# A two-layer graph network on one core: first transposes by DMA, half a tap sum behind the messages, first exponential and mask moved up, norm shifts on GpSimd

## The edit

- x of graph 0 is loaded already transposed (`xT`), where it was loaded by nodes, transposed by TensorE and copied by VectorE. The load of `xT` of graph 1 moves behind the second graph's adjacency rows, and the load of x by nodes for graph 0 behind the small constants.
- TensorE does the first two row blocks of graph 0's aggregation ahead of graph 1's first products. One of six spare products goes. The second half of tap sum B3 moves behind the messages.
- The shift of both norms, -mean times rstd, is -mean on VectorE and a product on GpSimd right behind the power; before, VectorE waited for the power and did both at once.
- The half of the norm that VectorE does in the prologue comes ahead of the split of x1; GpSimd's tap sums A2 and B2 wait for that half, where they waited for the shift.
- In pair 0 the first exponential goes ahead of the high half of the first mixed signal, the first mask ahead of the last low halves of the weights, and the next pair's first `scale_in` ahead of the combinations.

```diff
@@ sync
-            load_nodes(0, 0, False)
+            load_first_features(0)
             sync.dma_start(first_weights[:], t["first_weights"]).then_inc(first_in, 16)
-            sync.dma_start(xT[1][:], t["xT"][1:2].rearrange("a p n -> p (a n)")).then_inc(xT_in, 16)
             load_edges(0, 0, False)
             for b in range(NB):
                 sync.dma_start(second_rows[b][:, 0:N], second[:, b]).then_inc(adjN_second[b], 16)
+            load_first_features(1)
...
             sync.dma_start(columns[:], t["columns"]).then_inc(columns_in, 16)
+            load_nodes(0, 0, False)
@@ tensor
-            transpose_x()
             first_layer_in(0)
+            first_layer_adj(0, 0, 2)
             first_layer_in(1)
-            first_layer_adj(0)
+            first_layer_adj(0, 2)
             first_layer_adj(1)
-            spare_products(6)
+            spare_products(5)
             transpose_x1(0, 0)
             tap_sum("B1")
-            tap_sum("B3")
+            tap_sum("B3", 0, 1)
             transpose_x1(0, 1)
...
             messages(0, 0, 1)
+            tap_sum("B3", 1)
             pair_loop(body)
@@ scalar, pair 0
+                    exps(0, 0, True)
                     mixed_hi(0, 0, True)
-                    exps(0, 0, True)
@@ vector, norm
                 nc.vector.tensor_scalar(rs[s][:], m[s][:, :, 1], EPS, None, ALU.add).then_inc(var_ok, 1)
-            def norm_shift(pair, s, m, rs, sh, rstd_ok, shift_ok):
-                dve.wait_ge(rstd_ok, after(pair, s))
-                nc.vector.scalar_tensor_tensor(sh[s][:], m[s][:, :, 0], -1.0, rs[s][:], ALU.mult, ALU.mult).then_inc(shift_ok, 1)
+                nc.vector.tensor_scalar(sh[s][:], m[s][:, :, 0], -1.0, None, ALU.mult).then_inc(minus_mean_ok, 1)
@@ vector, pair 0
+                    mask(0, 0)
                     weights_lo(up_to("A3"), CONV2_WEIGHTS)
-                    mask(0, 0)
+                    scale_in(1, 0)
                     combine_near(0, par, True)
                     combine_far(0, True)
@@ vector, prologue
-            dve.wait_ge(xT_mm, 1)
-            nc.vector.tensor_copy(xT[0][:], bank(CONV1_BANK)).then_inc(xT_ok, 1)
...
             weights_lo(0, CONV1_WEIGHTS)
+            small_weights_folded()
+            second_half_norm()
             x1_lo(0, 0, 0)
-            first_shift(0, 1)
-            second_half_norm()
-            small_weights_folded()
@@ gpsimd
+            def times_rstd(sh, rs, ready, own, done):
+                pool.wait_ge(*ready)
+                pool.wait_ge(*own)
+                nc.gpsimd.tensor_tensor(sh, sh, rs, ALU.mult).then_inc(done, 1)
             def first_rsqrt(pair, s):
-                rsqrt(rstd[s][:], rstd[s][:], (var_ok, after(pair, s)), rstd_ok)
+                n = after(pair, s)
+                rsqrt(rstd[s][:], rstd[s][:], (var_ok, n), rstd_ok)
+                times_rstd(shift[s][:], rstd[s][:], (minus_mean_ok, n), (rstd_ok, n), shift_ok)
...
             def tap_sums_a2_b2():
-                pool.wait_ge(shift_ok, 2)
+                pool.wait_ge(half_norm, 1)
```

More of the change, by code:

```diff
@@ L193, in gnn_kernel @@
         adjT_in = [sem(f"adjT_in{s}") for s in range(2)]
-        xT_in, xT_mm, xT_ok, half_norm = sem("xT_in"), sem("xT_mm"), sem("xT_ok"), sem("half_norm")
+        xT_in, half_norm = [sem(f"xT_in{s}") for s in range(2)], sem("half_norm")
         xN_in = [sem(f"xN_in{s}") for s in range(2)]
@@ L201, in gnn_kernel @@
             "deg_ok dinv_ok y_mm yd_ok l0_mm z_ok y0_ok").split())
-        mv_ok, var_ok, rstd_ok, shift_ok, x1N_ok = (sem(x) for x in "mv_ok var_ok rstd_ok shift_ok x1N_ok".split())
+        mv_ok, var_ok, minus_mean_ok, rstd_ok, shift_ok, x1N_ok = (sem(x) for x in "mv_ok var_ok minus_mean_ok rstd_ok shift_ok x1N_ok".split())
         x1_mm, x1T_ok, x1h_ok, x1l_ok, c1_mm, h_ok, msg_mm, mb_ok, msg_ok = (sem(x) for x in (
@@ L218, in gnn_kernel @@
             sem(x) for x in "end_hn end_in end_q1 end_q2 end_n end_minus end_y1_mm end_out_first end_out_second ident_ok".split())
-        mv1_ok, var1_ok, rstd1_ok, shift1_ok, out_ok = (sem(x) for x in "mv1_ok var1_ok rstd1_ok shift1_ok out_ok".split())
+        mv1_ok, var1_ok, minus_mean1_ok, rstd1_ok, shift1_ok, out_ok = (sem(x) for x in "mv1_ok var1_ok minus_mean1_ok rstd1_ok shift1_ok out_ok".split())
         def summed(k):
@@ L262, in _, with load_first_features @@
         def _(sync):
+            def load_first_features(s):
+                sync.dma_start(xT[s][:], t["xT"][s:s + 1].rearrange("a p n -> p (a n)")).then_inc(xT_in[s], 16)
             def load_nodes(pair, s, reuse):
@@ L346, in split3 @@
                 return nc.tensor.matmul(o, wl, parts[0], start=False, stop=stop)
[L348 to L352, removed]
             def first_layer_in(s):
[L356 to L359, removed]
+                pe.wait_ge(xT_in[s], 16)
                 for b in range(NB):
@@ L363, in first_layer_in, with first_layer_adj @@
                 mm.then_inc(y_mm, 1)
[L365 to L368, removed]
+            def first_layer_adj(s, start=0, stop=NB):
+                if start == 0:
+                    pe.wait_ge(yd_ok, s + 1)
+                    nc.tensor.matmul(bank(ADJ_BANK[s]), ident, yd[s][:].rearrange("p b d -> p (b d)"), start=True, stop=False)
+                for mb in range(start, stop):
                     pe.wait_ge(adjT_in[0] if s == 0 else adjT_second[mb], 16)
@@ L372, in first_layer_adj @@
                                               yd[s][:, mb, :], start=False, stop=mb == NB - 1 and nb == NB - 1)
-                mm.then_inc(l0_mm, 1)
+                if stop == NB:
+                    mm.then_inc(l0_mm, 1)
             def aggregate(pair, s):
@@ L898, in blocks, with norm @@
                 return x.rearrange("p (b d) -> p b d", b=NB)
-            def norm(pair, s, src, m, st, rs, mv_ok, var_ok):
+            def norm(pair, s, src, m, st, rs, sh, mv_ok, var_ok, minus_mean_ok):
                 for b in range(NB):
@@ L943, in first_layer_norm @@
                 dve.wait_ge(y0_ok, after(pair, s))
-                norm(pair, s, y0[s], mv, stats, rstd, mv_ok, var_ok)
+                norm(pair, s, y0[s], mv, stats, rstd, shift, mv_ok, var_ok, minus_mean_ok)
             def second_half_norm():
@@ L1115, in second_norm @@
                 dve.wait_ge(y1_mm, after(pair, s))
-                norm(pair, s, blocks(bank(Y1_BANK[s])), mv1, stats1, rstd1, mv1_ok, var1_ok)
+                norm(pair, s, blocks(bank(Y1_BANK[s])), mv1, stats1, rstd1, shift1, mv1_ok, var1_ok, minus_mean1_ok)
             def norm_first_stats():
@@ L1135, in norm_variance @@
                 nc.vector.tensor_scalar(rstd1[s][:], mv1[s][:, :, 1], EPS, None, ALU.add).then_inc(var1_ok, 1)
+                nc.vector.tensor_scalar(shift1[s][:], mv1[s][:, :, 0], -1.0, None, ALU.mult).then_inc(minus_mean1_ok, 1)
             def out_norm_end():
@@ L1157, in state_end @@
                 nc.vector.scalar_tensor_tensor(minus_new[1][:, h], tz[1][:, h], 1.0, nT[1][:, h], ALU.subtract, ALU.mult).then_inc(end_minus, 1)
[L1159 to L1163, removed]
             def body(pair, par, first=False, last=False):
@@ L1184, in body @@
                     second_norm(pair - 1, 1)
-                    second_shift(pair - 1, 0)
-                if not last:
+                if not first and not last:
                     scale_in(pair + 1, 0)
-                if not first:
-                    second_shift(pair - 1, 1)
                 combine_mixed(pair, 0)
@@ L1204, in body @@
                 if not last:
-                    first_shift(pair + 1, 0)
                     first_layer_out(pair + 1, 1)
@@ L1211, in body @@
                     x1_lo(pair + 1, 1 - par, 0)
-                    first_shift(pair + 1, 1)
                 state_factor(pair, 0)
@@ L1288, in _ @@
             small_weights()
-            first_shift(0, 0)
             first_layer_out(0, 1)
@@ L1320, in _ @@
             state_end(1)
-            second_shift(PAIRS - 1, 0)
             norm_end_stats(0)
@@ L1324, in _ @@
             norm_variance(1)
-            second_shift(PAIRS - 1, 1)
             out_norm_end()
@@ L1342, in add_self_loops @@
                 nc.gpsimd.tensor_tensor(self_loops[s], self_loops[s], ident.unsqueeze(1).to_broadcast([P, NB, P]), ALU.add).then_inc(loops_ok, 1)
+            def times_rstd(sh, rs, ready, own, done):
+                pool.wait_ge(*ready)
+                pool.wait_ge(*own)
+                nc.gpsimd.tensor_tensor(sh, sh, rs, ALU.mult).then_inc(done, 1)
             def first_rsqrt(pair, s):
-                rsqrt(rstd[s][:], rstd[s][:], (var_ok, after(pair, s)), rstd_ok)
+                n = after(pair, s)
+                rsqrt(rstd[s][:], rstd[s][:], (var_ok, n), rstd_ok)
+                times_rstd(shift[s][:], rstd[s][:], (minus_mean_ok, n), (rstd_ok, n), shift_ok)
             def second_rsqrt(pair, s):
-                rsqrt(rstd1[s][:], rstd1[s][:], (var1_ok, after(pair, s)), rstd1_ok)
```

(3 more changed lines are left out.)

## The program it belongs to

```python
# layer 0: degree-normalised graph convolution
adj_hat = adj + I;  d = adj_hat.sum(-1) ** -0.5
x = layernorm(x + relu((d[:, :, None] * adj_hat * d[:, None, :]) @ x @ W.T + b))

# layer 1: convolution branch, message branch, GRU gates
h      = relu(bn1(conv1d(x.T, conv1_w)))              # 1 tap
x_conv = relu(bn2(conv1d(h, conv2_w, pad=8)) + x.T).T # 17 taps
s      = x @ w_se.T + b_se                            # 3 values per node
A      = exp(-pairwise_squared_distance(s))
x_nmp  = A @ relu(x @ w_msg.T + b_msg)
gi, gh = concat(x_conv, x_nmp) @ w_ih.T + b_ih, x @ w_hh.T + b_hh
r, z   = sigmoid(gi_r + gh_r), sigmoid(gi_z + gh_z)
n      = tanh(gi_n + r * gh_n)
x = layernorm(x + (1 - z) * n + z * x)
```

## Baseline

| what | value |
|---|---|
| time, median of 3 runs | 436.73 us (436.31 to 436.75) |
| profiled execution, own time | 439.38 us |
| its span in the trace | 437.6 us |
| PE busy | 419.7 us, 96% of the span |
| DVE busy | 357.0 us, 82% |
| ACT busy | 264.8 us, 61% |
| POOL busy | 135.1 us, 31% |
| chain that ended last: PE, DVE, ACT, DMA | 82%, 6%, 4%, 3% |

### Its profile

The page is one execution under the profiler, slowest core; times in us unless marked ns, Lnnn a source line. Parts: engine busy times, 40 slices in busy tenths (PEclk is TensorE's granted clock), DMA queues, the critical chain, the costliest instruction groups (busy, mean ns, idle before and its releaser), DMA issues.

```text
span 437.6 us, 6980 instructions
## 1 busy us (share of the span) xinstructions
PE 419.7 (96%) x2339; PEld 325.7 (74%) x2339; DVE 357.0 (82%) x895; ACT 264.8 (61%) x538; POOL 135.1 (31%) x128
## 2 busy tenths in 40 slices
PE   5998979999999999999999999999999999999993
PEld 4967836898478965889478975899568974889573
DVE  2388897898779987899689987899878987799745
ACT  3257763775566736767457746768357745765334
POOL 1051240424232270324413271323513251421213
PEclk9899999999999999999999999999999999999998
DMA  7940355107250355206360263405351073000011
GB/s 276 324 178 17 107 194 134 49 2 257 80 167 27 102 187 158 84 1 202 114 191 24 91 198 108 134 1 192 116 183 40 15 276 85 12 1 1 1 49 48
DMA packets 42644, 48.44 MB, mean 111 GB/s; under 512 B 1648, under 2 KB 25840, under 8 KB 42480
## 3 DMA queue, kind: packets, MB, share of 16 engines
q1 hardware_dynamic: 42608, 47.99, 33.9%
HBM read 43.79 MB, written 4.19 MB: 110 GB/s over the span
## 4 chain that ended last, share of the span: by engine, by line
PE 82%; DVE 6%; ACT 4%; DMA 3%; issue 3%; POOL 1%; DVEq 0%; SPq 0%; POOLq 0%; ACTq 0%
PE ps L344 16%; PE ps L345 15%; PE ps L346 15%; PE ps L380 10%; PE ps L488 10%; PE ps L428 3%; PE ps L386 3%; DMA first_weights<-in_first_weights 2%; PE ps L438 2%; PE ps L564 2%; PE ps L408 1%; PE ps L481 1%; DMA adjN<-in_adjN 1%; ACT adjN L666 1%; POOL rstd L1334 1%
## 5 line engine op out<-in xcount | busy, mean ns | idle before, releaser
L1334 POOL TENSOR_TENSOR rstd<-rstd,neg_half 128x4 f32<-128x4 f32 x32 | 49.8, 1556 | 148.7 <-DVE rstd L909 146.5
L344 PE MATMUL ps<-sig_h,w2h 128*128 128x256 f32 x320 | 92.8, 290 | 1.8 <-ACT sig_h L700 1.1
L345 PE MATMUL ps<-sig_l,w2h 128*128 128x256 f32 x320 | 90.8, 284 | 0.0
L346 PE MATMUL ps<-sig_h,w2l 128*128 128x256 f32 x320 | 90.7, 283 | 0.0
L344 PEld LDWEIGHTS ps<-sig_h,w2h 128*128 128x128 f32 x320 | 60.7, 190 | 4.6 <-ACT sig_h L700 2.3
L345 PEld LDWEIGHTS ps<-sig_l,w2h 128*128 128x128 f32 x320 | 60.4, 189 | 0.3
L346 PEld LDWEIGHTS ps<-sig_h,w2l 128*128 128x128 f32 x320 | 60.4, 189 | 0.0
L488 PE MATMUL ps<-em,msg 128*128 128x512 f32 x128 | 57.4, 592 | 0.0
L380 PE MATMUL ps<-adjT,yd 128*128 128x512 f32 x112 | 49.5, 594 | 2.5 <-POOL adjT L1342 1.8
L778 ACT ACTIVATE xch<-gc 128x512 fp32r<-128x512 f32 x16 | 16.8, 1096 | 51.9 <-DVE gc L1075 51.9
L1371 POOL TENSOR_TENSOR gate_tiles<-gate_tiles,x1T 128x512 f32<-128x512 f32 x16 | 23.8, 1490 | 65.4 <-DVE gate_tiles L1105 60.3
(11 more groups left out here) (169 smaller groups left out, 963.2 us busy)
## 6 DMA issues: line engine op xcount, KB each, us to landing
adjT<-in_adjT SPq DMA_DIRECT2D x15, 1024.0 KB, 5.3
adjN<-in_adjN SPq DMA_DIRECT2D x14, 1024.0 KB, 5.8
adjT<-in_adjT SPq DMA_DIRECT2D x18, 256.0 KB, 4.3
xN<-in_xN SPq DMA_DIRECT2D x16, 256.0 KB, 2.8
out<-mixed SPq DMA_DIRECT2D x15, 256.0 KB, 2.7
em<-in_w2T SPq DMA_DIRECT2D x1, 1088.0 KB, 7.0
adjN<-in_adjN SPq DMA_DIRECT2D x2, 512.0 KB, 3.9
gate_tiles<-in_staged SPq DMA_DIRECT2D x1, 576.0 KB, 8.5
```

The costliest lines, as they stand in the source:

```text
L344: nc.tensor.matmul(o, wh, parts[0], start=start, stop=False)
L345: nc.tensor.matmul(o, wh, parts[1], start=False, stop=False)
L346: return nc.tensor.matmul(o, wl, parts[0], start=False, stop=stop)
L1334: nc.gpsimd.tensor_tensor(out_, src, neg_half[:, 0:out_.shape[1]], ALU.pow).then_inc(done, 1)
```

## Measured

The edit saved 0.63% of the run time.

| | before | after |
|---|---|---|
| median of 5 runs | 436.75 us (436.31 to 439.79) | 435.19 us (434.70 to 435.40) |
| ratio of after to before | | 0.9937, 95% interval 0.9911 to 0.9962 |
| profiled execution, own time | 439.38 us | 435.29 us |
| its span | 437.6 us | 433.5 us |
| PE busy | 419.7 us | 418.1 us |

The change makes the kernel faster. The medians lie 1.56 us apart, the ratio says 0.63%, or 2.75 us of 436.75; its interval reaches from 0.38% to 0.89%. The kernel before scatters more than the kernel after, so a median of five says little about it: single executions of it came out between 436.1 and 440.1 us in all runs of this study, those of after between 433.9 and 436.6 us. The profiled execution of before is one of its long ones, so the 4.1 us between the two spans are not to be read as the gain.

A forecast was written before the change was run, and what follows sets the result against it. The prediction took TensorE to bound the kernel, busy 229.19 of 230.00 us from 190 to 420 us. It summed 436.7 - 1.5 (prologue) - 0.2 (pair 0) + 0.3 (end) = 435.3 us, range 434.0 to 436.5.

The forecast's parts named there:

- 1.5 (prologue): Before the loop: removed transposes and copy, reordered loads, a shorter norm half and a moved half tap sum together save 1.5 us.
- 0.2 (pair 0): Pair 0: earlier first mask, reload and self loops release the waiting aggregation; only 0.2 us taken, as early yd may wait.
- 0.3 (end): Last norm: the shift follows the 1.01 us power on GpSimd, costing some 0.3 us, between nothing and another 1.01 us.
- the two waits of one profile, 1.79 and 0.74 us: Pair 0 on TensorE: one aggregation waits 1.79 us for the self loops, the next 0.74 us more for the second graph's yd.
- the first mask would end some 1.5 us earlier: Pair 0: the first mask can end about 1.5 us earlier; its reload and the self loops release the waiting aggregation.
- The feared delay of the second mask by the early yd: Pair 0, strongest way to slower: early yd holds VectorE, second mask and reload come over 2 us late, about 437.8 us.
- what is saved on VectorE or GpSimd inside the loop should bring nothing: Inside the loop: with TensorE as the bound, savings on VectorE or GpSimd should bring nothing.
- The 1.4 us of transposes and copy: Prologue: graph 0's transposes (0.66 us) and copy (0.69 us) go, saving 1.4 us if x arrives with the weights.
- The half norm: Prologue, norm 1: VectorE's half takes 1.55 us beside GpSimd's tap sums; with these waiting behind it, under 0.8 us expected.
- ScalarE's half: Prologue, norm 1: ScalarE's half ends last, after the weight halves ahead of it, so not both savings arrive.
- The half tap sum: Prologue: the half tap sum moves into a wait of TensorE; no size of its own was given.

## Looking back

### Why the prediction was right in direction and half the size

The direction was right. The forecast was 436.7 - 1.5 (prologue) - 0.2 (pair 0) + 0.3 (end) = 435.3 us, and the median came out at 435.19 us. That agreement is luck: against the kernel before it, run beside it, the ratio is 0.9937, about 2.75 us where 1.4 us were forecast; taken from 436.73 us it gives 433.98 us, under the range of 434.0 to 436.5. The terms were wrong one by one. The prologue, which was to bring 1.5 us, brings nothing that the runs show; pair 0's order, set at 0.2 us, brings 1.6 us made alone; the shifts of the norms, set at nothing inside the loop, bring 1.0 us made alone.

- **The main cause is pair 0's order, and its term was too small by 1.4 us.** Made alone on the kernel before, the earlier exponential, mask and scaling brought 1.6 us (ratio 0.9963, interval 0.9941 to 0.9985: 0.0037 of 437.57), not 0.2 us. That it is larger than the 1.0 us of the shifts is not clear of the noise: the intervals overlap, and taken out of the changed kernel each of the two leaves it at 0.998 of before.

  Two things are in it. TensorE's waits in pair 0 are shorter, and the way from the first 17-tap product to the last pair with them, by 0.5 us (371.24 us in the second profile of before, 370.75 with the new order alone). And in the old order TensorE's wait for the self loops can be long enough that its granted clock falls: it measured 1.60 to 2.95 us in five profiles with the old order, at most 1.45 us in six with the new one, and the longest was followed by a clock of 0.50, the 1.2 GHz level, for some 3 us, and a way to the last pair 2.0 us longer. With the old order 41 of 105 executions had a mean clock of 0.994 or less, with the new one 1 of 53; in the kernel before those executions, 27 of 69, took 438.9 us on average, the others 437.1. By an estimate from these counts the clock is worth 27/69 of 1.8 us, 0.7 us, which with the 0.5 us makes 1.2 of the 1.6 us. That the falls in all those executions happen in pair 0 is argued from the counts; one trace shows it.

  The price looked only at the two waits of one profile, 1.79 and 0.74 us, and not at what a wait does to the products behind it. It was right that the first mask would end some 1.5 us earlier (1.74 us), but the reload behind it then took 7.5 us, where it had taken 6.6 us. The feared delay of the second mask by the early yd did not come: the yd ran at 48.43 us without a wait, and the second aggregation waited 0.71 us instead of 0.74.
- **The step that failed outright: "what is saved on VectorE or GpSimd inside the loop should bring nothing".** In the last pair it brings 0.97 us. With both shifts back on VectorE the stretch from the last gather to the next transposes is 17.71 us again, against 16.74 us; the shifts alone on the kernel before gave ratio 0.9977, 1.0 us of 437.57. VectorE stood 1.06 us waiting for the power of the norm ahead of the last combination. In the other pairs the saving does bring nothing: the way from the first 17-tap product to the last gather is the same within 0.06 us with either shift, since TensorE has the next pair's aggregations to do meanwhile; in the last pair it has none, and the gate products wait. TensorE's 229.19 busy of 230.00 us between 190 and 420 us was read as nothing to gain; of the 0.81 us missing there 0.70 us are this one wait.
- **The prologue's 1.5 us are not there.** With the whole prologue as it was before, and the rest of the change in place, the kernel took 435.16 us; with the new prologue 435.22 us on the same chip. The 1.4 us of transposes and copy lay on the path to the first products, but not on the path to the end of graph 0: the degrees end at 9.30 us (9.02 us in the second profile of the kernel before), yd behind them, and graph 1's x, now loaded later, holds TensorE 0.67 us more. So graph 1's aggregation starts at 16.44 us, against 16.14 us in the second profile of the kernel before. The half norm did shrink, 1.55 to 0.60 us, and ScalarE's half did end last, as forecast. The half tap sum did move into a wait of TensorE, one of 1.11 us, but the 17-tap products behind it started no sooner (33.94 us against 33.81). The chain of waits of one execution was taken for the typical one: it had a start in which the first weights came 2.5 us later (9.3 us instead of 6.8) and TensorE's clock fell from 11 to 14 us; a second profile of the same kernel reached the first 17-tap product 2.4 us sooner (33.81 us instead of 36.23).
- **The end** was right in kind: GpSimd's product behind the power takes 0.20 us, and the way to ScalarE's last norm is 0.15 us longer, half of the 0.3 us that were set.

What stays open is how the falls of the clock divide between the start and pair 0. Of the four profiles with the old order and the old prologue, two show the fall at the start, one in pair 0, one none; timed runs give only the mean clock. Nor is it shown why kernels with the old loads and the new order have none of 27 executions at 0.994 or less, though the first weights can come late in them as well; three of the 27 stand at 0.995, took 437.1 to 439.4 us, and may be such starts. And putting the shifts back on VectorE in the changed kernel cost more than the 0.8 us that its trace shows, 1.8 to 1.9 us by the ratios, on another chip than the changed kernel itself.

On the clock the Trainium skill says, in TensorE: Matmul & The Clock Gate, Part 1, that the monitor's window runs freely and does not begin with the kernel, so that the point at which the clock changes depends on where in it the matmuls fall. No run here shows the window. What the runs do show is that executions of one kernel part: the kernel before had a mean clock of 0.994 or less in 27 of 69. A wait of 2.48 us for the self loops left the clock at 1.00 in one execution, one of 2.95 us went ahead of a fall in another, and 2.4 us for the weights and 0.8 us for the copy, with 0.66 us of transposes between, went ahead of a fall in a third.

### What to carry to other kernels

When one engine is busy over 99% of a loop, look at the pairs at its ends by themselves: the turn that lacks the next turn's work is where a wait of another engine comes through. Price a wait of TensorE not only by its length but by what it can do to the clock behind it (here a wait of 2.95 us was followed by some 3 us at half the clock), and compare many executions' mean clocks before believing one trace. And before removing a step at the start of a chain, find what else its consumer waits for: here the degrees were ready no sooner.

### What the runs showed of the hardware

The power of 4 values per partition takes 1.01 us on GpSimd alone, but 2.99 and 3.05 us where VectorE masks 2048 elements per partition at the same time, which takes 2.29 us. The mask beside the power of 2.99 us at 399.92 us, in the kernel with its shifts back on VectorE:

```profile
399.75 2.29 DVE L1040 TENSOR_TENSOR em<-em,adjT 128x2048 f32<-128x2048 f32 x1
```

The Trainium skill, GPSIMD Engine Reference, section 8 (Key points), says that GpSimd shares its interfaces to SBUF with VectorE and contends with VectorE's instructions that have two inputs there. The mask is one, and the trace agrees, seven times in every profile (2.99 to 3.06 us); no run took the mask away to show that nothing else does it. A product of the same size takes 0.20 us on GpSimd, so the price is the power's and not that of the engine's instruction as such.

The spare products at the start, the same 9 in each execution, took 5.65 us in the first profile of the kernel before and 7.19 us in the second, though both records give a granted clock of 1.00 there. In the first, TensorE was done sooner and then idle longer before its weights. Why the pace differs is not shown. The timeline's row of the first profile, and that of the second:

```profile
1.19 5.65 PE L401 MATMUL ps<-gc 128*128 128x256 f32 x18 [1.19 <-DVE gc L1269]
```

```profile
1.18 7.19 PE L401 MATMUL ps<-gc 128*128 128x256 f32 x18 [1.18 <-DVE gc L1269]
```
